# Grouped cross-attention layers: a pair of scores and its exponential in another place, mean squares on another engine and in another tile

## The chip, the cores and the metric

The kernel runs on one core of a Trainium2 chip. The metric is the device time in microseconds (us) of the whole kernel; lower is better. The core's engines run side by side, each through its own program in order, and wait for each other by semaphores: PE (TensorE) multiplies matrices, DVE (VectorE), ACT (ScalarE) and POOL (GpSimd) work element by element, SP issues the DMAs.

## The reference

Four cross-attention layers follow each other on x, of 8 batches x 512 tokens x 512 channels. Layer 0 has 16 heads of 64, a bias on some columns of the logits, and no norm. The three layers that the change touches, the grouped layers, do this (8 batches of 512 tokens; the context `cond` has 512 rows of 1024):

```python
inv = rsqrt(mean(x * x, axis=-1) + 1e-5)          # RMS norm of each token
q = (x * inv * norm_w) @ wq                       # 16 heads of 32
k = cond @ wk; v = cond @ wv                      # 4 heads of keys and values
scores = einsum("btgrd,bsgd->bgrts", q, k) / sqrt(32)
attn = softmax(scores, axis=-1)
out = x + (einsum("bgrts,bsgd->btgrd", attn, v)) @ wo
```

## The kernel before, in words

`project_contexts` computes keys and values of all layers, `attention_layers` runs layer 0, and `grouped_layers` (line numbers from about 1440 to 2273) the other three. All 24 pairs of layer and batch (`it`, called a batch here) run through one pipeline, and each batch has four tiles (`t` = 0 to 3), one for each group of four heads that share keys; a tile holds all 512 tokens, the tokens in the free dimension.

A tile on PE consists of: 16 `maximum` matmuls, which compute scores in another orientation only to get each row's largest (they run 22 matmuls ahead of their tile, so up to two tiles earlier); `project_q` of the tile three ahead (12 matmuls in three parts of high and low halves); `turn`, which transposes the maxima of the next tile; eight pairs of `scores(n)`, n = 0 to 7, which add the negative maximum by an extra row of the operand; `outputs(kt)`, four quarters of probabilities times values, two of them in the next tile; `denominators` of the tile before; and a quarter of `project_out` of an earlier batch. The order of these is written out by hand in `batch` of the tensor block.

The other engines follow: DVE reduces each `maximum` (`reduce_max`, line 1961), normalises outputs (`normalise`, 2002), makes the low halves of x (`split_x`, 1971) and of weights (`rest_wo`, `rest_wq`), and turns and inverts denominators. ACT does the exponentials (1828), copies the turned maxima into the queries' extra row (`shift`, 1819, in two halves of two copies) and rounds to high halves. POOL adds up probabilities (`sum_probs`, 1720 and 1722) and makes low halves of queries and outputs (`rest_q`, 1727; `rest_output`, 1731). In front of each tile POOL's program has `leave_port`: it waits until DVE has finished operations that read two operands from SBUF (normalise, split_x, rest_*, the additions of squares).

Who waits for whom around the border of two tiles: `scores(n)` writes the PSUM banks that `exponential(n-2)` reads, two banks alternate; `scores(0)` of the next tile also waits for `shift(0)`, which waits for `turn`. `maximum(i)` writes the bank that the reduction of `i-2` has read.

The mean squares of x for batch `it+2`: ACT squares x in t=1 (`squares`, 1797); DVE adds the four quarters in t=2 (`add_squares`, 1924 and 1926); ACT rounds the sum (`round_squares`, 1801) and DVE takes the low half in t=3 (`rest_squares`, 1930); PE sums over the partitions in t=3 with two matmuls by ones (`sum_squares`, 2101 and 2102) into the bank of the outputs, DVE transposes the result (`turn_squares`, 1936), scales and inverts it (`invert_mean_square`, 1941 and 1943). In t=0 of the next batch ACT takes the root (`inv_rms`, 1805, which needs another activation table, so a table load stands before and after it), and DVE spreads it (`spread_roots`, 1948). In the border lines of PE's program that the change touches, the end of a tile reads:

```python
maximum(it, t, 11)
outputs(it, t, 1, par)
turn(*at(it, t + 1))
maximum(it, t, 12)
scores(it, t, 6)
maximum(it, t, 13)
scores(it, t, 7)
maximum(it, t, 14)
maximum(it, t, 15)
```

Of the kernel before, what the change touches and what calls it, by code (L numbers as in the profile page):

```python
# [1443 lines left out]
def grouped_layers(nc, name, x_out, k_scratch, v_scratch, wq, wo, shared, norm_w):  # L1444
# [9 lines left out]
    SQ = 5  # L1454
# [7 lines left out]
    with ExitStack() as mem:  # L1462
# [238 lines left out]
        def _(pool):  # L1701
# [11 lines left out]

            def sum_probs(it, t, n):
                g, hp = tile_no(it, t), n % (H // 2)
                wait(pool, summed, g * SUMS + max(n - H + 1, 0))
                pool.wait_ge(exped, g * NS + n + 1)
                if n >= NS - H // 2:
                    pool.wait_ge(pv, (g + 1) * KT)
                    pool.tensor_tensor(probs[:, n], sums[:, hp], probs[:, n], ALU.add).then_inc(summed, 1)  # L1720
                else:
                    pool.tensor_tensor(sums[:, hp], (probs if n < H else sums)[:, hp], probs[:, n], ALU.add)\  # L1722
                        .then_inc(summed, 1)
# [10 lines left out]
            def leave_port(it, t):  # L1734

                wait(pool, normed, tile_no(it, t) - 1)
                if t == 0 and it > 0 and there(it, T):
                    pool.wait_ge(x_split, (it + 1) * CK + 2)
                if t == 1:
                    if there(it, T):  # L1740
                        pool.wait_ge(x_split, (it + 2) * CK)
                        where(pool, it, it % 2, B - 1, lambda: pool.wait_ge(w_split, 2 * (it // B) + 3))
                    where(pool, it, it % 2, 1, lambda: pool.wait_ge(w_split, 2 * (it // B) + 2))
                if t == 2 and there(it, 2 * T):
                    pool.wait_ge(sq_step, (it + 2) * SQ + 3)
                if t == 3 and there(it, 2 * T):
                    pool.wait_ge(sq_step, (it + 3) * SQ)

            def batch(it, par):
                for t in range(T):  # L1750
                    leave_port(it, t)
                    if there(it, t - 1):
                        sum_probs(*at(it, t - 1), 6)
                        sum_probs(*at(it, t - 1), 7)
                    if there(it, t - 2):
                        rest_output(*at(it, t - 2), par if t >= 2 else 1 - par)
                    sum_probs(it, t, 2)
                    sum_probs(it, t, 3)
                    if there(it, t + AHEAD):
                        rest_q(*at(it, t + AHEAD))  # L1760
                    sum_probs(it, t, 4)
                    sum_probs(it, t, 5)

# [13 lines left out]
        def _(act):  # L1777
# [62 lines left out]
            def batch(it, par):  # L1840
                for t in range(T):
# [10 lines left out]
                    if t == (1 if it == 0 else 0) and there(it, T):  # L1852
                        inv_rms(it + 1)
                    exponential(it, t, 2)
                    exponential(it, t, 3)
                    if isinstance(it, int) and it == 0 and t == 0:
                        round_squares(1)
                    if there(it, t + AHEAD):
# [10 lines left out]
                    if t == 2 and there(it, 2 * T):  # L1869
                        round_squares(it + 2)  # L1870
                        round_x(it + 2, 1)
                    if t == 0 and there(it, T):
                        round_x(it + 1, 3)
                        where(act, it, par, B - 1, lambda: round_wq(it // B + 1))
                    if there(it, t + 1):
                        shift(*at(it, t + 1), 0)
                    exponential(it, t, 6)
# [18 lines left out]
        def _(dve):  # L1896
# [21 lines left out]
            def inverted(it, t):  # L1918

                return min(it + 2 + (t == T - 1), N)  # L1920

            def add_squares(n):
                dve.wait_ge(sq_step, n * SQ + 1)
                dve.tensor_tensor(sq[:, 0:2, :], sq[:, 0:2, :], sq[:, 2:4, :], ALU.add).then_inc(sq_step, 1)  # L1924
                dve.wait_ge(sq_step, n * SQ + 2)
                dve.tensor_tensor(sq[:, 0, :], sq[:, 0, :], sq[:, 1, :], ALU.add).then_inc(sq_step, 1)  # L1926

            def rest_squares(n):
                dve.wait_ge(sq_step, (n + 1) * SQ - 1)
                dve.tensor_tensor(sq_lo[:, :], sq[:, 0, :], as_f32(sq_hi[:, :]), ALU.subtract).then_inc(sq_step, 1)  # L1930

            def turn_squares(n, from_bank):
                dve.wait_ge(ssum_done, n + 1)
                if n > 1:
                    dve.wait_ge(recip_made, (n - 2) * T + T - 2)
# [78 lines left out]
            def batch(it, par):  # L2014
                first = isinstance(it, int) and it == 0
                for t in range(T):
# [11 lines left out]
                    if t == 2 and there(it, 2 * T):  # L2028
                        add_squares(it + 2)
                    if t == 3 and there(it, 2 * T):  # L2030
                        split_x(it + 2, 0)
                        rest_squares(it + 2)
# [3 lines left out]
                    if t == T - 1 and there(it, 2 * T):  # L2036
                        turn_squares(it + 2, OUTB)
                    maximum(it, t, 4)
                    if t == T - 1 and there(it, 2 * T):
                        invert_mean_square(it + 2)  # L2040
# [3 lines left out]
                    if t == 0 and first:  # L2044
                        add_squares(1)
# [3 lines left out]
                    if t == 0 and first:  # L2049
                        rest_squares(1)  # L2050
# [41 lines left out]
        def _(pe):  # L2092
# [69 lines left out]
            def outputs(it, t, kt, par):  # L2162
# [3 lines left out]
                if kt == 0:  # L2166
# [3 lines left out]
                    if t == T - 1 and there(it, 2 * T):  # L2170
                        pe.wait_ge(ms_turned, it + 3)
# [43 lines left out]
            def batch(it, par):  # L2215
                for t in range(T):
# [9 lines left out]
                    if t == T - 1 and there(it, 2 * T):  # L2226
                        pe.wait_ge(out_taken, tile_no(it, t))
                        sum_squares(it + 2, OUTB)
# [23 lines left out]
                    maximum(it, t, 11)  # L2252
                    outputs(it, t, 1, par)
                    turn(*at(it, t + 1))
                    maximum(it, t, 12)
                    scores(it, t, 6)
# [87 lines left out]
```

## Time and profile before

| | us |
|---|---|
| three runs, median | 4072.68 |
| three runs, lowest and highest | 4070.07, 4073.19 |
| the profiled execution | 4072.36 |
| its span, from first to last instruction | 4070.5 |

The mean granted clock of TensorE is 0.986 of full speed. In the profile a line such as L1961 is line 1961 of the kernel; `x1536` is a count of instructions; a timeline row gives start and length in us and, in brackets, how long the engine had been idle before it and which instruction released it. A pair of scores is two matmuls, so two instructions stand in one row. Matmuls are pipelined: each lasts about 0.4 us, and a new one begins about every 0.23 us, so the distance between starts tells more than the length. The grouped layers fill the second half of the span; the rows below are of batches 8 and 9 of 24, ordinary ones, and of the last tiles.

### The profile page before, as it was taken

Reading aid. Unit: us, or ns where it says so; the run is one execution under the profiler, and the core shown is the slowest. Engines: PE = TensorE matmul, PEld = TensorE weight load, DVE = VectorE, ACT = ScalarE, POOL = GpSimd, SP = SyncE. Lnnn points to the kernel's source line nnn. Section 1 sums busy time; section 2 is a strip of 40 time slices with the busy share of each in tenths; the row PEclk is TensorE's granted clock in tenths of the full one; section 3 lists DMA queues with packets and bytes.
Section 4 is the critical chain, followed back from the end, with each engine's and each line's share of the span. In section 5 each row is a group of like instructions: output and inputs, shape, how many; then the busy total and the mean of one; then the engine's idle time right before and its main releaser. Section 6 shows DMA issues by size and latency. Waiting matters only on the chain. (4 is left out here: it accounts for less than half of the span.)

```text
span 4070.5 us, 51441 instructions
## 1 busy us (share of the span) xinstructions
PE 3938.8 (97%) x18678; PEld 2624.8 (64%) x18678; DVE 2358.8 (58%) x3500; ACT 2020.4 (50%) x2632; POOL 2249.1 (55%) x1101
## 2 busy tenths in 40 slices
PE   9999999998999999999979999999999999999998
PEld 7888888886566656666544555555555555555554
DVE  3221210011755576556637777777777777777775
ACT  3111221121544454444527667766676666666664
POOL 0000000001655575556637888888888888788887
PEclk9999999998999999999979999999999999999999
DMA  5333522233645554555423333333233333333322
GB/s 186 130 136 132 171 97 85 77 116 90 162 124 137 136 140 130 137 134 128 127 70 88 88 88 91 103 96 102 84 104 90 91 107 97 90 93 97 94 78 67
DMA packets 312791, 446.96 MB, mean 110 GB/s; under 512 B 44728, under 2 KB 116408, under 8 KB 312552
## 3 DMA queue, kind: packets, MB, share of 16 engines
q1 hardware_dynamic: 312552, 443.84, 38.5%
q8 instruction: 141, 2.31, 0.2%
q14 instruction: 98, 0.80, 0.1%
HBM read 215.07 MB, written 102.77 MB: 78 GB/s over the span
## 5 line engine op out<-in xcount | busy, mean ns | idle before, releaser
L1961 DVE TENSOR_REDUCE a_max_cols<-a_ps 128x1 f32<-128x512 f32 x1536 | 1028.2, 684 | 235.1 <-PE a_ps L2126 225.3
L1828 ACT ACTIVATE a_probs<-a_ps 128x1024 f32<-128x1024 f32 x768 | 774.8, 1025 | 452.1 <-PE a_ps L2158 447.0
L2126 PE MATMUL a_ps<-a_k_ops,a_q_ops 96*128 96x512 f32 x1536 | 661.1, 432 | 38.4 <-DVE a_max_cols L1961 21.3
L1720 POOL TENSOR_TENSOR a_probs<-a_sums,a_probs 128x1024 f32<-128x1024 f32 x192 | 456.0, 2396 | 322.4 <-DVE x_lo L1971 85.8
L807 POOL MEMSET a_ident<- 128x128 f32 x1 | 0.2, 206 | 974.6 <-issue 974.6
L2158 PE MATMUL a_ps<-a_q_ops,a_k_ops 128*128 128x512 f32 x1536 | 492.7, 402 | 22.7 <-ACT a_probs L1828 22.7
L1047 DVE TENSOR_REDUCE a_max_cols<-a_ps 128x1 f32<-128x512 f32 x512 | 340.8, 688 | 273.6 <-PE a_ps L1211 273.5
L2126 PEld LDWEIGHTS a_ps<-a_k_ops,a_q_ops 96*128 96x128 f32 x1536 | 292.7, 191 | 317.0 <-issue 146.0
L1722 POOL TENSOR_TENSOR a_sums<-a_probs 128x1024 f32<-128x1024 f32 x192 | 456.5, 2397 | 12.8 <-ACT a_probs L1828 12.7
L1722 POOL TENSOR_TENSOR a_sums<-a_sums,a_probs 128x1024 f32<-128x1024 f32 x192 | 454.1, 2385 | 2.8 <-ACT a_probs L1828 2.7
L2174 PE MATMUL a_ps<-a_probs,a_v 128*32 128x512 f32 x3072 | 390.3, 603 | 0.6 <-ACT a_probs L1828 0.6
L303 DVE TENSOR_TENSOR cp_c_lo<-cp_raw,cp_c_hi 128x1024 fp32r<-128x1024 f32 x64 | 78.4, 1226 | 524.8 <-ACT cp_c_hi L247 524.7
L2158 PEld LDWEIGHTS a_ps<-a_q_ops,a_k_ops 128*128 128x128 f32 x1536 | 285.2, 191 | 99.7 <-issue 50.1
L958 ACT ACTIVATE a_probs<-a_ps 128x1024 f32<-128x1024 f32 x256 | 262.4, 1027 | 154.7 <-PE a_ps L1236 125.9
L830 POOL TENSOR_TENSOR a_sums<-a_probs 128x1024 f32<-128x1024 f32 x64 | 152.7, 2386 | 331.9 <-ACT a_probs L958 331.9
L830 POOL TENSOR_TENSOR a_sums<-a_sums,a_probs 128x1024 f32<-128x1024 f32 x128 | 303.2, 2369 | 10.0
L1819 ACT ACTIVATE a_q_ops<-a_ps 1x512 fp32r<-1x512 f32 x384 | 226.1, 589 | 157.2 <-PE a_ps L2149 147.4
L411 PE MATMUL cp_ps<-cp_w_hi,cp_c_lo 128*128 128x512 f32 (+1 forms) x768 | 284.9, 371 | 0.0
L411 PE MATMUL cp_ps<-cp_w_lo,cp_c_hi 128*128 128x512 f32 (+1 forms) x768 | 284.9, 371 | 0.0
L411 PE MATMUL cp_ps<-cp_w_hi,cp_c_hi 128*128 128x512 f32 (+1 forms) x768 | 284.8, 371 | 0.0
L392 PE MATMUL cp_ps<-cp_c_hi,cp_w_hi 128*128 128x512 f32 x704 | 275.1, 391 | 8.7 <-DVE cp_w_lo L297 8.6
L1236 PE MATMUL a_ps<-a_q_ops,a_k_ops 128*128 128x512 f32 x1024 | 281.5, 397 | 1.6 <-ACT a_probs L958 1.2
(157 smaller groups left out, 7190.3 us busy)
## 6 DMA issues: line engine op xcount, KB each, us to landing
a_k_ops<-k_scratch SPq DMA_DIRECT2D x192, 256.0 KB, 4.4
a_q_ops<-a_qn_hi SPq DMA_DIRECT2D x768, 64.0 KB, 2.0
k_scratch<-cp_out SPq DMA_DIRECT2D x88, 512.0 KB, 2.8
cp_raw<-in_ctx_t SPq DMA_DIRECT2D x64, 512.0 KB, 4.0
a_q_ops<-a_qn_hi SPq DMA_DIRECT2D x256, 128.0 KB, 2.3
x_raw<-out_t SPq DMA_DIRECT2D x25, 1024.0 KB, 7.3
a_q_ops<-a_qn_lo SPq DMA_DIRECT2D x384, 64.0 KB, 2.0
a_x_res<-out_t SPq DMA_DIRECT2D x92, 256.0 KB, 3.1
```

The lines of the kernel that those rows point to most:

```text
L392: done = pe.matmul(ps[:, m % BANKS, :], w[:, k, n * P:(n + 1) * P], c[par][:, k, :], start=(k == 0 and i == 0), stop=(k == KC - 1 and i == 2))
L411: done = pe.matmul(ps[:, v_bank(n), 0:w], c[par][:, k, t * P:(t + 1) * P], v[:, k, c0:c0 + w], start=(k == 0 and i == 0), stop=(k == KC - ...
L830: pool.tensor_tensor(sums[:, hp], (probs if i == 1 else sums)[:, hp], probs[:, n], ALU.add)\
L1047: dve.tensor_reduce(max_cols[:, t % 2, col:col + 1], bank(max_bank(p)), AX.X, ALU.max, negate=True).then_inc(reduced, 1)
L1236: last = pe.matmul(bank(2 * (n % 2) + j), k_ops[:, s, k_head(h), p, kt * P:(kt + 1) * P], q_ops[:, s, h, p, :], start=(p == 0), stop=(p == ...
L1720: pool.tensor_tensor(probs[:, n], sums[:, hp], probs[:, n], ALU.add).then_inc(summed, 1)
L1722: pool.tensor_tensor(sums[:, hp], (probs if n < H else sums)[:, hp], probs[:, n], ALU.add)\
L1828: act.activation(probs[:, n], ps[:, 2 * (n % 2):2 * (n % 2) + 2, :], ACT.Exp).then_inc(exped, 1)
L1961: dve.tensor_reduce(max_cols[:, t % 2, col:col + 1], bank(b), AX.X, ALU.max, negate=True)\
L2126: pe.matmul(bank(b), q_ops[0:SHIFT, s, h, q * P:(q + 1) * P], k_ops[0:SHIFT, s, :], start=True, stop=True).then_inc(smax, 1)
L2158: last = pe.matmul(bank(2 * (n % 2) + j), k_ops[:, s, kt * P:(kt + 1) * P], q_ops[:, s, 2 * hp + j, :], start=True, stop=True)
L2174: last = pe.matmul(ps[h * d:(h + 1) * d, OUTB, :], v[:, par, kt, t * d:(t + 1) * d], probs[:, kt * (H // 2) + h // 2, h % 2, :], start=(kt ...
```

## The change

On PE, `scores(6)` and `maximum(12)` stand before `outputs(1)` and `turn`. On ACT, exponential 6 stands before the first half of `shift`. The three additions of squares and the low half of their sum move from DVE to POOL, as four instructions of 128x512: the first at the end of POOL's t=1, the next two in t=2 before `sum_probs(2)`, the last at the end of t=3. `round_squares` moves on ACT from t=2 to t=3. `sum_squares`, `turn_squares` and `invert_mean_square` move from t=3 to t=0 of the next batch, where `inv_rms`, now after exponential 2, waits for them in the same tile. POOL's `leave_port` loses its waits for the additions, and in t=3 waits for `split_x` instead. The first batch has its own places for these.

```diff
--- before.py
+++ after.py
@@ -1451,7 +1451,7 @@
     N, G = L * B, L * B * T
     scale = d ** -0.5
     SUMS = (KT - 1) * (H // 2)
-    SQ = 5
+    SQ = CK + 2
     LEAD = M + 6
     XQ = CK + 2
     LAG = T + 1
@@ -1711,6 +1711,15 @@
             pool.memset(as_f32(k_ops[SHIFT:P, :, :]), 1.0).then_inc(consts, 1)
             pool.wait_ge(consts, 3)
 
+            def sum_squares(n, quarters=range(1, CK)):
+                for k in quarters:
+                    pool.wait_ge(sq_step, n * SQ + k)
+                    pool.tensor_tensor(sq[:, 0, :], sq[:, 0, :], sq[:, k, :], ALU.add).then_inc(sq_step, 1)
+
+            def rest_squares(n):
+                pool.wait_ge(sq_step, (n + 1) * SQ - 1)
+                pool.tensor_tensor(sq_lo[:, :], sq[:, 0, :], as_f32(sq_hi[:, :]), ALU.subtract).then_inc(sq_step, 1)
+
             def sum_probs(it, t, n):
                 g, hp = tile_no(it, t), n % (H // 2)
                 wait(pool, summed, g * SUMS + max(n - H + 1, 0))
@@ -1741,10 +1750,8 @@
                         pool.wait_ge(x_split, (it + 2) * CK)
                         where(pool, it, it % 2, B - 1, lambda: pool.wait_ge(w_split, 2 * (it // B) + 3))
                     where(pool, it, it % 2, 1, lambda: pool.wait_ge(w_split, 2 * (it // B) + 2))
-                if t == 2 and there(it, 2 * T):
-                    pool.wait_ge(sq_step, (it + 2) * SQ + 3)
                 if t == 3 and there(it, 2 * T):
-                    pool.wait_ge(sq_step, (it + 3) * SQ)
+                    pool.wait_ge(x_split, (it + 2) * CK + 1)
 
             def batch(it, par):
                 for t in range(T):
@@ -1754,12 +1761,22 @@
                         sum_probs(*at(it, t - 1), 7)
                     if there(it, t - 2):
                         rest_output(*at(it, t - 2), par if t >= 2 else 1 - par)
+                    if isinstance(it, int) and it == 0 and t == 0:
+                        sum_squares(1)
+                    if t == 2 and there(it, 2 * T):
+                        sum_squares(it + 2, range(2, CK))
                     sum_probs(it, t, 2)
+                    if isinstance(it, int) and it == 0 and t == 0:
+                        rest_squares(1)
                     sum_probs(it, t, 3)
                     if there(it, t + AHEAD):
                         rest_q(*at(it, t + AHEAD))
                     sum_probs(it, t, 4)
                     sum_probs(it, t, 5)
+                    if t == 1 and there(it, 2 * T):
+                        sum_squares(it + 2, range(1, 2))
+                    if t == 3 and there(it, 2 * T):
+                        rest_squares(it + 2)
 
             for t in range(AHEAD):
                 rest_q(0, t)
@@ -1849,12 +1866,14 @@
                     exponential(it, t, 1)
                     if isinstance(it, int) and it == 0 and t == 0:
                         squares(1)
-                    if t == (1 if it == 0 else 0) and there(it, T):
+                    if t == 1 and it == 0:
+                        inv_rms(1)
+                    exponential(it, t, 2)
+                    if t == 0 and it > 0 and there(it, T):
                         inv_rms(it + 1)
-                    exponential(it, t, 2)
-                    exponential(it, t, 3)
                     if isinstance(it, int) and it == 0 and t == 0:
                         round_squares(1)
+                    exponential(it, t, 3)
                     if there(it, t + AHEAD):
                         round_q(*at(it, t + AHEAD))
                     exponential(it, t, 4)
@@ -1867,14 +1886,15 @@
                     if t == 1 and there(it, 2 * T):
                         squares(it + 2)
                     if t == 2 and there(it, 2 * T):
+                        round_x(it + 2, 1)
+                    if t == 3 and there(it, 2 * T):
                         round_squares(it + 2)
-                        round_x(it + 2, 1)
                     if t == 0 and there(it, T):
                         round_x(it + 1, 3)
                         where(act, it, par, B - 1, lambda: round_wq(it // B + 1))
+                    exponential(it, t, 6)
                     if there(it, t + 1):
                         shift(*at(it, t + 1), 0)
-                    exponential(it, t, 6)
                     exponential(it, t, 7)
                     if there(it, t + 1):
                         shift(*at(it, t + 1), 1)
@@ -1917,22 +1937,12 @@
 
             def inverted(it, t):
 
-                return min(it + 2 + (t == T - 1), N)
-
-            def add_squares(n):
-                dve.wait_ge(sq_step, n * SQ + 1)
-                dve.tensor_tensor(sq[:, 0:2, :], sq[:, 0:2, :], sq[:, 2:4, :], ALU.add).then_inc(sq_step, 1)
-                dve.wait_ge(sq_step, n * SQ + 2)
-                dve.tensor_tensor(sq[:, 0, :], sq[:, 0, :], sq[:, 1, :], ALU.add).then_inc(sq_step, 1)
-
-            def rest_squares(n):
-                dve.wait_ge(sq_step, (n + 1) * SQ - 1)
-                dve.tensor_tensor(sq_lo[:, :], sq[:, 0, :], as_f32(sq_hi[:, :]), ALU.subtract).then_inc(sq_step, 1)
+                return min(it + 2, N)
 
             def turn_squares(n, from_bank):
                 dve.wait_ge(ssum_done, n + 1)
                 if n > 1:
-                    dve.wait_ge(recip_made, (n - 2) * T + T - 2)
+                    dve.wait_ge(recip_made, (n - 1) * T - 1)
                 dve.transpose(turned_cols(), bank(from_bank)).then_inc(ms_turned, 1)
 
             def invert_mean_square(n):
@@ -2025,29 +2035,23 @@
                         where(dve, it, par, 1, lambda: rest_wo(it // B))
                         if there(it, T):
                             where(dve, it, par, B - 1, lambda: rest_wq(it // B + 1))
-                    if t == 2 and there(it, 2 * T):
-                        add_squares(it + 2)
                     if t == 3 and there(it, 2 * T):
                         split_x(it + 2, 0)
-                        rest_squares(it + 2)
                     maximum(it, t, 1)
                     maximum(it, t, 2)
                     maximum(it, t, 3)
-                    if t == T - 1 and there(it, 2 * T):
-                        turn_squares(it + 2, OUTB)
+                    if t == 0 and not first and there(it, T):
+                        turn_squares(it + 1, OUTB)
                     maximum(it, t, 4)
-                    if t == T - 1 and there(it, 2 * T):
-                        invert_mean_square(it + 2)
+                    if t == 0 and not first and there(it, T):
+                        invert_mean_square(it + 1)
                     if t == 1 and first:
                         spread_roots(1)
                     maximum(it, t, 5)
-                    if t == 0 and first:
-                        add_squares(1)
                     if there(it, t + AHEAD):
                         take_q(*at(it, t + AHEAD))
                     maximum(it, t, 6)
                     if t == 0 and first:
-                        rest_squares(1)
                         turn_squares(1, FB)
                     turn_denominators(*at(it, t - 1))
                     maximum(it, t, 7)
@@ -2167,8 +2171,8 @@
                     if t == 0:
                         pe.wait_ge(v_in, (it + 1) * DMA)
                     wait(pe, out_taken, g)
-                    if t == T - 1 and there(it, 2 * T):
-                        pe.wait_ge(ms_turned, it + 3)
+                    if t == 0 and it > 0 and there(it, T):
+                        pe.wait_ge(ms_turned, it + 2)
                 pe.wait_ge(exped, g * NS + (kt + 1) * (H // 2))
                 for h in range(H):
                     last = pe.matmul(ps[h * d:(h + 1) * d, OUTB, :], v[:, par, kt, t * d:(t + 1) * d],
@@ -2223,9 +2227,9 @@
                     maximum(it, t, 2)
                     project_q(*at(it, t + AHEAD), range(1))
                     maximum(it, t, 3)
-                    if t == T - 1 and there(it, 2 * T):
+                    if t == 0 and it > 0 and there(it, T):
                         pe.wait_ge(out_taken, tile_no(it, t))
-                        sum_squares(it + 2, OUTB)
+                        sum_squares(it + 1, OUTB)
                     project_q(*at(it, t + AHEAD), range(1, 2))
                     scores(it, t, 2)
                     maximum(it, t, 4)
@@ -2250,10 +2254,10 @@
                     project_out(it, t, par, 2)
                     project_out(it, t, par, 3)
                     maximum(it, t, 11)
+                    scores(it, t, 6)
+                    maximum(it, t, 12)
                     outputs(it, t, 1, par)
                     turn(*at(it, t + 1))
-                    maximum(it, t, 12)
-                    scores(it, t, 6)
                     maximum(it, t, 13)
                     scores(it, t, 7)
                     maximum(it, t, 14)
```

## Rows read from the trace of the kernel before

**Rows 1.** The page, parts 1 and 2: engines' busy time; POOL in 40 slices.
```profile
PE 3938.8 (97%) x18678; PEld 2624.8 (64%) x18678; DVE 2358.8 (58%) x3500; ACT 2020.4 (50%) x2632; POOL 2249.1 (55%) x1101
...
POOL 0000000001655575556637888888888888788887
```

**Rows 2.** Timeline of PE, t=3 into t=0: start, length, line, [idle <-releaser].
```profile
2842.19 1.06 PE L2174 MATMUL a_ps<-a_probs,a_v 128*32 128x512 f32 x8
2843.18 0.66 PE L2149 MATMUL a_ps<-a_ident,a_max_cols 128*128 128x128 f32 x4
...
2844.38 0.40 PE L2126 MATMUL a_ps<-a_k_ops,a_q_ops 96*128 96x512 f32 x1
...
2845.07 0.97 PE L2126 MATMUL a_ps<-a_k_ops,a_q_ops 96*128 96x512 f32 x2
2846.25 0.70 PE L2158 MATMUL a_ps<-a_q_ops,a_k_ops 128*128 128x512 f32 x2 [0.20 <-ACT a_probs L1828]
```

**Rows 3.** Timeline of ACT, the same border of tiles.
```profile
2843.88 1.19 ACT L1819 ACTIVATE a_q_ops<-a_ps 1x512 fp32r<-1x512 f32 x2 [2.43 <-PE a_ps L2149]
2845.09 1.94 ACT L1828 ACTIVATE a_probs<-a_ps 128x1024 f32<-128x1024 f32 x2
```

**Rows 4.** Timeline of DVE, the same border, and the end of t=0.
```profile
2844.11 2.68 DVE L1961 TENSOR_REDUCE a_max_cols<-a_ps 128x1 f32<-128x512 f32 x4 [0.76 <-PE a_ps L2126]
...
2864.95 0.70 DVE L1948 STREAM_TRANSPOSE a_inv<-a_inv_col 128x512 f32<-128x512 f32 x1
```

**Rows 5.** Timeline of PE: starts of tiles, and stalls, of one batch.
```profile
2806.24 0.70 PE L2158 MATMUL a_ps<-a_q_ops,a_k_ops 128*128 128x512 f32 x2 [0.19 <-ACT a_probs L1828]
...
2811.01 0.49 PE L2126 MATMUL a_ps<-a_k_ops,a_q_ops 96*128 96x512 f32 x1
...
2826.17 0.70 PE L2158 MATMUL a_ps<-a_q_ops,a_k_ops 128*128 128x512 f32 x2 [0.20 <-ACT a_probs L1828]
2826.71 0.39 PE L2126 MATMUL a_ps<-a_k_ops,a_q_ops 96*128 96x512 f32 x1
...
2865.78 0.70 PE L2158 MATMUL a_ps<-a_q_ops,a_k_ops 128*128 128x512 f32 x2 [0.20 <-ACT a_probs L1828]
```

**Rows 6.** Timeline of DVE at the start of t=2.
```profile
2807.81 0.68 DVE L2002 TENSOR_TENSOR a_stage<-a_out_raw,a_stage 128x512 f32<-128x512 f32 x1
...
2809.66 0.69 DVE L1926 TENSOR_TENSOR a_sq<-a_sq 128x512 f32<-128x512 f32 x1
```

**Rows 7.** Timeline of POOL, from the middle of t=1 to the next t=0.
```profile
2800.98 1.30 POOL L1727 TENSOR_TENSOR a_qn_lo<-a_qf,a_qn_hi 128x512 fp32r<-128x512 f32 x1
2802.23 4.74 POOL L1722 TENSOR_TENSOR a_sums<-a_sums,a_probs 128x1024 f32<-128x1024 f32 x2
2810.49 4.75 POOL L1720 TENSOR_TENSOR a_probs<-a_sums,a_probs 128x1024 f32<-128x1024 f32 x2 [3.51 <-DVE a_sq L1926]
...
2822.41 4.70 POOL L1722 TENSOR_TENSOR a_sums<-a_sums,a_probs 128x1024 f32<-128x1024 f32 x2
...
2849.25 4.75 POOL L1720 TENSOR_TENSOR a_probs<-a_sums,a_probs 128x1024 f32<-128x1024 f32 x2 [2.82 <-DVE a_x_more_lo L1971]
```

**Rows 8.** Timelines of DVE and POOL, near the end of the kernel.
```profile
4023.59 2.36 DVE L2002 TENSOR_TENSOR a_stage<-a_out_raw,a_stage 128x512 f32<-128x512 f32 x1
...
4023.02 5.14 POOL L1722 TENSOR_TENSOR a_sums<-a_sums,a_probs 128x1024 f32<-128x1024 f32 x2
```

**Rows 9.** Timelines of PE and DVE in t=3; line 1941: least/median/longest ns.
```profile
2830.86 0.39 PE L2101 MATMUL a_ps<-a_sq_hi,a_ones_r 128*128 128x512 f32 x1
...
2834.61 0.25 DVE L1943 RECIPROCAL a_ms_col<-a_ms_col 128x16 f32<-128x16 f32 x1
...
L1941 DVE TENSOR_SCALAR a_ms_col<-a_cols x24: 165/1040/1312, 2083.0 to 3881.1; 128x16 f32<-128x16 f32 x24
```

**Rows 10.** Timeline of ACT in t=0.
```profile
2851.23 1.28 ACT L1805 ACT_TABLE_LOAD   x1
...
2854.05 1.94 ACT L1828 ACTIVATE a_probs<-a_ps 128x1024 f32<-128x1024 f32 x2
```

## Prediction

> **What bounds the kernel now.** The change lies in the grouped layers, so I read the page's engine table first: PE is busy 97% of the span; POOL, at 55%, stands at eight tenths and more in the slices of the second half, where these layers run [rows 1]. A busy share says little about one stage, so next comes the timeline of PE at the border of two tiles [rows 2]. A tile's start is its `scores(0)`. Between matmuls PE advances without a hole; only at the border does it stand. `maximum(14)` begins at 2845.07, its successor `maximum(15)` ends at 2846.04, and the next tile's `scores(0)` begins at 2846.25, 0.20 us after that and released by ACT. Uninterrupted, a maximum and a pair of scores take 0.70 us (2844.38 to 2845.07), so `scores(0)` could have come at about 2845.55. Some 0.7 us per border is lost.
>
> ACT's timeline says to whom [rows 3]: the turn ends, two copies of `shift(0)` run 2843.88 to 2845.06, then exponentials 6 and 7. Each takes about 1.0, so exponential 6 ends near 2846.11, and `scores(0)` follows 0.14 later, because it overwrites the bank that exponential 6 reads. DVE is the second limit [rows 4]: four reductions run back to back from 2844.11, 0.69 each; `maximum(15)` needs the bank of 13, whose reduction, the second, ends at 2845.50, and so cannot start before 2845.55.
>
> The starts of successive tiles [rows 5] give the periods: 19.93 us for t=2 (2806.24 to 2826.17), 20.08 for t=3 (to 2846.25), 19.53 for t=0 (to 2865.78). t=2 has one stall of its own: `maximum(3)` at 2811.01, 4.77 after the start, because DVE's two additions of squares hold it after the normalisation, until 2810.35 [rows 6]. t=3 carries the two matmuls of `sum_squares`.
>
> **The change part by part.** The sum is made against the profiled execution, 4072.36 us (span 4070.5), 0.3 below the median of 4072.68.
>
> *Scores 6 and exponential 6 earlier.* Nothing is added on PE: `scores(6)` and `maximum(12)` move ahead of the second quarter of values, so turn moves 0.70 later, from 2843.18 to 2843.88 [rows 2]. Exponential 6 now runs while PE multiplies the values. The copies follow the turn at 2844.58 and end at 2845.76 (1.19 for two [rows 3]). With the same 0.14, `scores(0)` comes at 2845.91. `maximum(13)` keeps its place, so DVE's limit stays: `maximum(15)` at 2845.55, `scores(0)` one maximum later (a third of 0.70, and more after a stall), 2845.8 to 2845.9. Both limits agree: 0.34 us per border, 95 borders: **-32.8 us**. What is late next is DVE. Bounds: 0.1 (the turn held back) to 0.41 (no wait left but DVE's), -9.5 to -39.
>
> *Border from t=0 to t=1.* There `spread_roots`, 0.70 [rows 4], stands between reductions 13 and 14. Reduction 13 ends at 2845.50 in the clock of [rows 2], the transpose near 2846.1, reduction 14 near 2846.7. The next tile's `maximum(0)` needs it and would otherwise come 0.54 after 2845.91, at 2846.45 (0.54 is the distance from 2826.17 to 2826.71 [rows 5]). The stall, with restarting, gives the border's gain back: 0.35 in 23 batches, **+8.0**. Bounds 0 and +9.
>
> *DVE's squares go.* The stall of t=2 (19.93 against 19.53, 0.4) goes: 22 batches, **-9.0**. The subtraction of t=3 goes too, hidden before. `sum_squares`, two matmuls of 0.23, only moves from t=3 to t=0: 0.
>
> *The same work on POOL.* Three additions and a subtraction of 128x512. POOL's subtraction of that shape takes 1.30 [rows 7], started 1.25 apart; I take 1.28 and call it c. POOL's own program of a tile takes 16.62 (2810.49 to 2827.11) of 19.5, and before the change its slack and its waits covered all of it. What c costs is not POOL's time but the port. One row shows it: DVE's normalisation, usually 0.68 [rows 6], took 2.36 from 4023.59, while POOL's sum that began at 4023.02 and another, 5.14 for both, were running [rows 8]: it ended about 0.55 after the first of them (2.37 long, half of the 4.74 of [rows 7]). So a DVE operation with two SBUF inputs that meets a running POOL operation ends 0.55 after that. The Trainium skill (SBUF — State Buffer, Who interferes with whom) has this as a rule: a DVE instruction with two SBUF inputs and a GpSimd instruction that reads SBUF contend, and whichever starts first keeps the port for its whole instruction. By the rule, as by that row, the terms below stand; costed at the usual 0.68 each, the next term would be 0.
>
> Follow POOL through a batch; times are after the tile's start. t=1 ended 0.73 into t=2 (2802.23 + 4.74 against 2806.24 [rows 5, 7]); with tiles 0.34 shorter, 1.07. Then comes the first addition, to 2.35. The normalisation is ready 1.57 after the start (2807.81 [rows 6]), waits, and ends at 2.90: later than the usual 2.25, earlier than the 4.11 of the additions today, so no stall. POOL's next program starts at 3.03 (2.99 in the undisturbed t=0 [rows 2, 7]), takes 16.62 and two additions with their chained wait (2.6), and ends at 22.25, 3.1 into t=3. Now the normalisation of t=3 meets sum 5, ends at 3.65, and the split of x behind it at 4.25. Today an end at 4.11 cost 0.4; so 0.55 here, 22 batches: **+12.1**. In t=3 POOL starts at 4.4, ends at 22.3 with the last subtraction, 2.55 into t=0; normalisation and split there end at 3.7, inside the 3.8 that costs nothing. In general the stall of t=3 is 3c - 3.3: bounds 0 (c = 1.1) to 1.8 (c = 1.7), 0 to +40.
>
> *Mean squares a tile later.* The chain runs `sum_squares`, transpose, scale, reciprocal; in t=3 it began 4.69 after the start (2830.86) and ended at 8.69 (2834.61 + 0.25) [rows 5, 9]. In t=0 it now ends on ACT's path: `inv_rms` waits there with exponential 3 behind it. Table load, root and table load take 2.82 (2851.23 to 2854.05 [rows 10]), so exponential 3 ends near 12.7. PE needs it for `scores(5)`, about 13.5 into t=0 with `sum_squares` before it. Cost 0, covered by some 0.6; bounds 0 and 0.7 a batch (+15). Sum 3 on POOL waits for exponential 3 too, but POOL has that slack in t=0.
>
> *Other edits.* No DMA is issued more or less often; `rest_q` in t=2 ends about 1.1 later, and its loads are needed a tile later. The first batch has an order of its own, and in two batches the casts of new weights now stand before exponential 6 and the copies: together -2 to +4, taken as +1.
>
> Sum: -32.8 + 8.0 - 9.0 + 12.1 + 1 = -20.7, so **4072.4 - 20.7 = 4051.7 us**, 4052.
>
> **The rivals.** *A, the port is not met:* POOL's short operations are nearer to 1.1, or DVE gets in between two of them. For it: 1.25 from start to start. Against it: sum 5 itself, a long one, spans the moment. The +12.1 falls away and half of the +8.0: 4036.
>
> *B, the wait only changes its owner:* the copies, 0.70 later, hold `scores(0)` nearly as long, gain 0.1. Against it: ACT is idle before the copies in [rows 3]. Longer tiles give POOL room, so the port's 12.1 and most of the 8.0 go as well: -9.5 - 9.0 + 2.3 + 1 = -15, 4057.
>
> *C, slower by the port:* the meetings cost both sides. In [rows 8] POOL's pair took 5.14, not 4.75, when DVE got in between; at 0.4 more per short operation, c = 1.68, the stall of t=3 is 1.7 and t=0 gets one of 0.45. That is 1.6 more per batch, +35: 4087. It decides from c = 1.5, where the whole gain is gone. Against it: the short operations are not interrupted if DVE waits.
>
> *D, ACT held by the mean squares:* the scaling of 128x16 took 165 ns at the least, 1040 in the median [rows 9], and so waits for something other than its own work. If in t=0 it is released one POOL operation later, 1.25, `scores(5)` stalls 0.65 in 22 batches, +14: 4066, no change. The Trainium skill (the same section) states that tensor_scalar can enter the two-port mode and then contends with GpSimd; the duration of these rows agrees.
>
> **How the numbers follow.** Forecast 0.5, A 0.2, B 0.08, C 0.1, D 0.12. A measurement of this kernel can tell some 0.2%, 8 us, from no change: below 4064.5 is faster, above 4080.8 slower. Forecast, A and B are faster, with a little of the forecast's spread lost to "same"; D is "same"; C is slower: 0.74, 0.15, 0.11. The range reaches from below A (a border gain of 0.41 adds -6) to past D, with C outside: 4030 to 4074.
>
> **What would show it.** In the profile after: tiles of t=2 at about 19.2, t=3 near 19.75, t=0 near 19.7, t=1 near 19.5; ACT's copies after exponential 6, and `scores(0)` released by the copies; normalisations of over 0.68 in t=2, t=3 and t=0, and POOL's additions at about 1.3. Wrong would be: `scores(5)` of t=0 waiting on ACT (D), `maximum(3)` of t=3 over 1 us late (C), normalisations all of 0.68 (A), a period of t=2 near 19.5 (B).

## The result, and the profile after

The changed kernel takes 4050.61 us (median of five runs, 4049.48 to 4051.62), against 4072.68: a ratio of 0.9948 with a 95% interval of 0.9933 to 0.9962. The forecast was 4052.0. The profiled execution took 4049.48, its span 4047.7, so 22.8 less than the span before.

In ordinary batches (no new weights; batches 2 to 6, 8, 10 to 14, 16, 18 to 21) the mean distance between the starts of successive tiles, read from PE's timeline as in [rows 5], is this, in us:

| | t=0 | t=1 | t=2 | t=3 | batch |
|---|---|---|---|---|---|
| before | 19.51 | 19.58 | 19.94 | 20.08 | 79.11 |
| forecast | 19.7 | 19.5 | 19.2 | 19.75 | 78.15 |
| after | 19.94 | 19.57 | 19.12 | 19.79 | 78.41 |

These sixteen batches give 11.3 of the 22.8. Four batches with new weights give 5.1, the first 2.9, the last two 2.4, the second loses 0.4. The first tile of the grouped layers starts 1.6 earlier, which no edit explains: no edit of this document acts ahead of it, and in the profiled executions of all its kernels it starts anywhere between 2120.8 and 2125.3.

The page's busy times after, and POOL's slices:

```profile
PE 3924.1 (97%) x18678; PEld 2620.8 (65%) x18678; DVE 2365.0 (58%) x3431; ACT 2032.5 (50%) x2632; POOL 2363.0 (58%) x1193
...
POOL 0000000000755575557538899889889988898987
```

POOL has 92 instructions and 114 us more than in [rows 1] (1.24 each), while DVE, with 69 instructions fewer, is busy 6 us longer: part of its busy time is now waiting for POOL, as the rows of the port below show.

The border of two tiles after (timelines of PE and of ACT, t=3 into t=0; columns as in [rows 2]):

```profile
2918.56 1.07 PE L2178 MATMUL a_ps<-a_probs,a_v 128*32 128x512 f32 x8
2919.56 0.65 PE L2153 MATMUL a_ps<-a_ident,a_max_cols 128*128 128x128 f32 x4
...
2920.75 0.99 PE L2130 MATMUL a_ps<-a_k_ops,a_q_ops 96*128 96x512 f32 x2
2921.57 0.65 PE L2162 MATMUL a_ps<-a_q_ops,a_k_ops 128*128 128x512 f32 x2
```

```profile
2918.44 1.03 ACT L1845 ACTIVATE a_probs<-a_ps 128x1024 f32<-128x1024 f32 x1 [0.78 <-PE a_ps L2162]
2920.25 1.18 ACT L1836 ACTIVATE a_q_ops<-a_ps 1x512 fp32r<-1x512 f32 x2 [0.78 <-PE a_ps L2153]
2921.46 1.02 ACT L1845 ACTIVATE a_probs<-a_ps 128x1024 f32<-128x1024 f32 x1
```

Exponential 6 now runs under the values, and the copies follow the turn at once. From `maximum(14)` to the next `scores(0)` it is 0.82 (2920.75 to 2921.57), where it was 1.18 (2845.07 to 2846.25 in [rows 2]), and PE shows no idle time before it. The copies end at 2921.43, 0.14 before `scores(0)`: it no longer waits for ACT.

At the border of t=0 and t=1 the stall came that the forecast had priced (timelines of DVE and PE):

```profile
2941.04 0.70 DVE L1958 STREAM_TRANSPOSE a_inv<-a_inv_col 128x512 f32<-128x512 f32 x1
2941.66 1.94 DVE L1971 TENSOR_REDUCE a_max_cols<-a_ps 128x1 f32<-128x512 f32 x3
```

```profile
2941.52 0.65 PE L2162 MATMUL a_ps<-a_q_ops,a_k_ops 128*128 128x512 f32 x2
2942.37 0.50 PE L2130 MATMUL a_ps<-a_k_ops,a_q_ops 96*128 96x512 f32 x1 [0.20 <-DVE a_max_cols L1971]
```

The port, in t=2 and t=3 of batch 10, which start at 2961.09 and 2980.21 (timeline of POOL, then of DVE, then of PE):

```profile
2957.76 4.73 POOL L1731 TENSOR_TENSOR a_sums<-a_sums,a_probs 128x1024 f32<-128x1024 f32 x2
2962.44 1.29 POOL L1717 TENSOR_TENSOR a_sq<-a_sq 128x512 f32<-128x512 f32 x1
2964.36 4.77 POOL L1729 TENSOR_TENSOR a_probs<-a_sums,a_probs 128x1024 f32<-128x1024 f32 x2 [0.63 <-DVE a_stage L2012]
...
2970.31 2.66 POOL L1717 TENSOR_TENSOR a_sq<-a_sq 128x512 f32<-128x512 f32 x2
...
2978.90 4.72 POOL L1731 TENSOR_TENSOR a_sums<-a_sums,a_probs 128x1024 f32<-128x1024 f32 x2
```

```profile
2962.61 1.66 DVE L2012 TENSOR_TENSOR a_stage<-a_out_raw,a_stage 128x512 f32<-128x512 f32 x1
...
2981.74 2.43 DVE L2012 TENSOR_TENSOR a_stage<-a_out_raw,a_stage 128x512 f32<-128x512 f32 x1
2984.10 0.68 DVE L1981 TENSOR_TENSOR x_lo<-x_raw,x_hi 128x512 fp32r<-128x512 f32 x1
```

```profile
2985.43 0.50 PE L2130 MATMUL a_ps<-a_k_ops,a_q_ops 96*128 96x512 f32 x1 [0.64 <-DVE a_max_cols L1971]
```

The normalisation of t=2 meets POOL's first addition, that of t=3 meets sum 5, which ends at 2983.62, and they end 0.54 and 0.55 after what they meet: 2964.27 after 2963.73, 2984.17 after 2983.62. Of the 96 normalisations of the changed kernel 63 take over 0.8 us, and 61 of these end 0.55 after a POOL operation, so this is the rule here and no accident of two rows. In t=2 the delay is free; in t=3 the split behind it ends at 2984.78, 4.57 after the start, and PE stands 0.64 before `maximum(3)`. In t=0 the normalisation takes 1.58, which costs nothing either.

What the forecast had at nothing is the mean square in t=0 (timelines of DVE, POOL, PE and ACT; t=0 starts at 2921.57):

```profile
2928.94 1.25 DVE L1951 TENSOR_SCALAR a_ms_col<-a_cols 128x16 f32<-128x16 f32 x1
2930.23 0.25 DVE L1953 RECIPROCAL a_ms_col<-a_ms_col 128x16 f32<-128x16 f32 x1
...
2930.94 0.67 DVE L1966 TENSOR_TENSOR a_qf<-a_ps,a_inv 128x512 f32<-128x512 f32 x1
```

```profile
2925.41 4.75 POOL L1729 TENSOR_TENSOR a_probs<-a_sums,a_probs 128x1024 f32<-128x1024 f32 x2 [1.29 <-DVE x_lo L1981]
```

```profile
2930.55 1.07 PE L2178 MATMUL a_ps<-a_probs,a_v 128*32 128x512 f32 x8
2931.72 1.06 PE L2195 MATMUL a_ps<-a_probs,a_ones 128*32 128x512 f32 x8
```

```profile
2929.14 1.28 ACT L1822 ACT_TABLE_LOAD   x1
...
2932.04 1.02 ACT L1845 ACTIVATE a_probs<-a_ps 128x1024 f32<-128x1024 f32 x1
```

The scaling of 128x16 elements lasts until 2930.19, 0.03 after POOL's pair of sums (2930.16). q is taken behind it, until 2931.61, and the denominators start 0.11 later: 1.17 after the values, where 0.88 is the distance when nothing holds them (rows in experiment 6). The denominators have to wait for the taking of q, because their bank is the one from which q is taken. On ACT the table load starts at 2929.14, before the reciprocal does, and exponential 3 ends at 2933.06, 11.5 into the tile; PE shows no wait for it.

### The profile page after: what moved, and what is told of

Same layout as the page of the kernel before. It is cut to its first block and busy times, and to the rows that moved or that the text cites. A ratio compares the mean times of both kernels' runs of the same rounds, so it can differ in the third digit from the quotient of the medians.

```text
span 4047.7 us, 51486 instructions
## 1 busy us (share of the span) xinstructions
PE 3924.1 (97%) x18678; PEld 2620.8 (65%) x18678; DVE 2365.0 (58%) x3431; ACT 2032.5 (50%) x2632; POOL 2363.0 (58%) x1193
## 5 line engine op out<-in xcount | busy, mean ns | idle before, releaser
L1845 ACT ACTIVATE a_probs<-a_ps 128x1024 f32<-128x1024 f32 x768 | 786.3, 1024 | 489.1 <-PE a_ps L2162 481.0
L958 ACT ACTIVATE a_probs<-a_ps 128x1024 f32<-128x1024 f32 x256 | 262.3, 1026 | 153.5 <-PE a_ps L1236 125.7
L392 PE MATMUL cp_ps<-cp_c_lo,cp_w_hi 128*128 128x512 f32 x704 | 274.9, 391 | 0.0
```

The lines of the kernel that those rows point to most:

```text
L392: done = pe.matmul(ps[:, m % BANKS, :], w[:, k, n * P:(n + 1) * P], c[par][:, k, :], start=(k == 0 and i == 0), stop=(k == KC - 1 and i == 2))
L1845: act.activation(probs[:, n], ps[:, 2 * (n % 2):2 * (n % 2) + 2, :], ACT.Exp).then_inc(exped, 1)
```

## The experiments

Times are medians over the runs; the kernel before had medians of 4071.47, 4071.95 and 4072.18 beside them, so a difference of about 1 us cannot be told from nothing.

**1. Only the new order on PE and ACT.** The kernel before, with these two edits alone:

```diff
                     maximum(it, t, 11)
+                    scores(it, t, 6)
+                    maximum(it, t, 12)
                     outputs(it, t, 1, par)
                     turn(*at(it, t + 1))
-                    maximum(it, t, 12)
-                    scores(it, t, 6)
...
+                    exponential(it, t, 6)
                     if there(it, t + 1):
                         shift(*at(it, t + 1), 0)
-                    exponential(it, t, 6)
```

> Only the new order on PE and ACT; the mean squares as before. Border theory (the gain is the border of two tiles; the moved mean squares give back through the port what they save): 4047 us, 4044 to 4050, at or below the whole change; tiles t=0 19.2, t=2 19.6 with its old stall, t=3 19.7, every normalisation of ordinary batches 0.68. Rival (the moved squares carry a good part of the gain): 4058 to 4063. Rival (the wait only changes its owner): 4063 or more.

Measured: 4041.64, ratio 0.9924 (0.9910 to 0.9937), below the range of the border theory and faster than the whole change by 9. Tiles 19.11, 19.58, 19.53, 19.67. The border gives 0.40 and not 0.34 (t=0: 19.51 to 19.11), t=1 gains nothing, t=2 keeps its stall. So the moved mean squares cost the whole change about 9 us.

**2. Only the mean squares moved.** The whole change with the order at the border put back.

> Only the mean squares moved; PE's and ACT's order at the border as before. Border theory: tiles are long enough that POOL ends sooner, so the stall of t=2 goes and a stall of 0.1 in t=3 and of 0.2 in t=0 come: 4068 us, 4063 to 4072. Rival (the moved squares carry a good part of the gain): 4058 to 4062.

Measured: 4063.42, ratio 0.9979 (0.9970 to 0.9988), just inside the border theory's range, at its lower end. Tiles 19.99, 19.59, 19.53, 19.69: t=2 loses its stall, t=0 gains 0.02 on top of the 0.46 that `sum_squares` brings, t=3 keeps 0.16 over 19.53 (normalisation of 1.67 in it). The stall of 0.2 in t=0 that the border theory expected did not come. The profiled execution was the fastest of the eleven, 4059.72, and gains 12.6: the ordinary batches give 5.2; the rest lies mainly in the first batch (3.1), in those with new weights (4.8) and at the start (1.9). Of the 4.8 two tiles make up 2.9, and these ran at a higher granted clock than in the kernel before (last section). Alone the move is worth some 8 us; beside the new border it costs about 9, because in shorter tiles POOL's program ends later against the moment when DVE needs the port: the normalisation of t=3 takes 1.67 here and 2.43 in the whole change.

**3. The two halves of the order, each alone.** PE's edit alone, then ACT's edit alone, on the kernel before.

> Only PE's new order (scores 6 ahead of the values); ACT still copies before exponential 6; mean squares as before. Border theory (turn is 0.7 later, the copies wait for it, exponential 6 waits behind them although its scores are long there): the next scores(0) comes 0.7 later than before, ordinary t=0 19.5 to 20.2, 95 borders, 4138 us, 4120 to 4145. Rival (PE's order alone brings the gain): 4041 to 4048.

> Only ACT's new order (exponential 6 ahead of the copies); PE still makes scores 6 behind turn; mean squares as before. Border theory (ACT now waits for scores 6, which come 0.7 after turn, and then has the same three operations to do): ordinary t=0 19.5 to 20.2, 4138 us, 4120 to 4145. Rival (ACT's order alone brings the gain, or the three operations take the same in either order): 4041 to 4073.

Measured: 4134.72 and 4126.03, one run each; ordinary t=0 20.21 and 20.16. PE's border, with what released it, first with PE's edit alone, then with ACT's alone:

```profile
2979.45 0.69 PE L2158 MATMUL a_ps<-a_q_ops,a_k_ops 128*128 128x512 f32 x2 [0.89 <-ACT a_probs L1828]
```

```profile
2974.87 0.73 PE L2158 MATMUL a_ps<-a_q_ops,a_k_ops 128*128 128x512 f32 x2 [0.80 <-ACT a_q_ops L1819]
```

Both expectations came in. With PE's edit alone `scores(0)` waits for exponential 6 behind the late copies, with ACT's alone for the copies behind the late exponential 6. Each half makes the kernel slower, by 63 and 54 us, and only both together make it faster: ACT must have exponential 6 behind it when the turn comes, and for that its scores must have come first.

**4. POOL's short operations one to a tile.**

```diff
                     if t == 2 and there(it, 2 * T):
-                        sum_squares(it + 2, range(2, CK))
+                        sum_squares(it + 2, range(2, 3))
+                    if t == 3 and there(it, 2 * T):
+                        sum_squares(it + 2, range(3, CK))
...
-                    if t == 3 and there(it, 2 * T):
-                        rest_squares(it + 2)
```

and `rest_squares(it + 1)` behind `leave_port` in t=0.

> The whole change with POOL's four short operations one to a tile: second addition in t=2, third in t=3, the subtraction at the start of t=0 behind POOL's wait for the port. Port theory: POOL ends about 2.05 after the start of t=3 instead of 3.4, the stall of t=3 goes (19.73 to 19.2), 4038 us, 4036 to 4042. Rival (the late maximum(3) of t=3 has another cause than the port, or POOL's total load is what counts): 4049 to 4052.

Measured: 4049.57, no gain: the expectation missed. But t=3 fell to 19.11 as the port theory says, with a normalisation of 1.07 instead of 2.43:

```profile
2982.57 1.07 DVE L2014 TENSOR_TENSOR a_stage<-a_out_raw,a_stage 128x512 f32<-128x512 f32 x1
```

And t=0 rose from 19.94 to 20.52. Its rows (DVE, POOL, PE):

```profile
2929.13 1.86 DVE L1953 TENSOR_SCALAR a_ms_col<-a_cols 128x16 f32<-128x16 f32 x1
```

```profile
2926.20 4.76 POOL L1729 TENSOR_TENSOR a_probs<-a_sums,a_probs 128x1024 f32<-128x1024 f32 x2
```

```profile
2932.52 1.07 PE L2197 MATMUL a_ps<-a_probs,a_ones 128*32 128x512 f32 x8 [0.71 <-issue]
```

t=0 starts at 2921.84 here. With the subtraction ahead of them POOL's sums end 9.12 into the tile (2930.96) instead of 8.59, the scaling of the mean square again 0.03 behind (2930.99), q is taken later, and PE stands 0.71 before the denominators. What t=3 gained went to the same port one tile on.

**5. `spread_roots` one reduction earlier**, ahead of `maximum(13)` instead of behind it.

> The whole change with spread_roots one reduction earlier on DVE, between maxima 12 and 13, where DVE is idle 0.85. Border theory: t=1 starts without its stall of 0.3 before values: t=0 and t=1 together 0.35 shorter in 23 batches, 4042 us, 4040 to 4045. Rival (reduction 13 or the copies hold that border anyway): 4049 to 4052.

Measured: 4043.02, ratio 0.9930 (0.9916 to 0.9943), as the border theory had it; t=1 19.10, the other three tiles as in the whole change. The transpose fits into idle time of DVE.

**6. The inversion behind the taking of q.**

```diff
-                    if t == 0 and not first and there(it, T):
-                        invert_mean_square(it + 1)
...
                         take_q(*at(it, t + AHEAD))
+                    if t == 0 and not first and there(it, T):
+                        invert_mean_square(it + 1)
```

> The whole change with the scaling and inversion of the mean square behind the taking of q on DVE in t=0. Theory of the late q (in t=0 the scaling waits for POOL's running sum, q is taken late, and the denominators on PE wait for it): the denominators of t=0 lose their 0.29 stall, t=0 falls from 19.93 to 19.6, 4044 us, 4042 to 4047. Rival (denominators wait for POOL's sums): 4050 to 4052. Rival (ACT's root then comes too late for exponential 3 and PE waits at scores 5): over 4053.

Measured: 4043.74, ratio 0.9933 (0.9919 to 0.9947); t=0 19.63. The denominators follow the values by 0.88 again:

```profile
2928.98 1.06 PE L2178 MATMUL a_ps<-a_probs,a_v 128*32 128x512 f32 x8
2929.86 1.04 PE L2195 MATMUL a_ps<-a_probs,a_ones 128*32 128x512 f32 x8
```

So it was q, and not POOL's sums, that held them. The 6.9 us of the medians are not all this wait: in the profiled executions, 5.7 apart, the sixteen ordinary batches give 4.6, and the same two tiles as in experiment 2 give 3.2 by a higher granted clock (the other places lose 2). The 0.31 of t=0 is the surer number.

**7. One more short operation on POOL in t=2.**

```diff
                         sum_squares(it + 2, range(2, CK))
+                        pool.wait_ge(sq_step, (it + 2) * SQ + CK)
+                        pool.tensor_tensor(sq[:, 1, :], sq[:, 2, :], sq[:, 3, :], ALU.add)
```

> The whole change with one more addition of 128x512 on POOL in t=2, into a part of the squares that is no longer read. Port theory: POOL ends 1.28 later in t=3, the normalisation there waits that much longer, t=3 grows from 19.73 to 21.0, 22 batches: 4079 us, 4074 to 4084; t=2 stays 19.12. Rival (POOL has slack, 16.6 of work in a tile of 19.1, and the operation is hidden): 4050 to 4053.

Measured: 4079.42, ratio 1.0019 (1.0010 to 1.0029). t=3 is 20.98, 1.19 longer for 1.28 more work, t=2 19.12 as in the whole change. The normalisation of t=3:

```profile
2994.01 3.57 DVE L2014 TENSOR_TENSOR a_stage<-a_out_raw,a_stage 128x512 f32<-128x512 f32 x1
```

3.57 instead of 2.43. A short operation that lies within POOL's idle time by count of busy microseconds costs almost its full length on PE, through the port. This is the slope behind rival C of the prediction, at a dose that was chosen.

**8. All three remedies (4, 5 and 6 together)**, and the same with the first two batches left as in the whole change.

> The whole change with the short operations of POOL one to a tile, spread_roots one reduction earlier, and the inversion behind the taking of q. If the three stalls (t=3 by the port, border of t=0 and t=1, late q in t=0) are what the change still loses and they are separate: t=0 19.6, the other tiles 19.1, 4018 us, 4014 to 4024. Rival (they cover each other, so that the next wait takes their place): 4030 or more.

> As the run with all three remedies, but batches 0 and 1 keep the places of the whole change, because there POOL is still late from the start and the second batch lost 3.3 us (t=0 23.1 instead of 19.8). If that is all that was lost: 4020 us, 4017 to 4023. Rival (batch 1 pays the same a tile later): 4023 to 4026.

Measured: 4023.74, ratio 0.9880 (0.9865 to 0.9895), tiles 19.60, 19.19, 19.14, 19.11; and 4022.69, ratio 0.9880 (0.9863 to 0.9896). The first lies at the upper end of its range. The separate gains, 7.6 and 6.9 by experiments 5 and 6 and 15 for the stall of t=3 (0.68 in 22 batches), would give 4021; respacing now pays, since the scaling no longer stands ahead of q. The difference lies mainly in the second batch, which takes 88.11 here and 84.43 in the whole change. With the first two batches left alone it takes 84.58, but the first takes 0.8 more, and of the 3.3 expected about 1 shows in the medians: inside their spread, so whether leaving them alone helps stays open. Both beat the whole change by over 26 us.

**9. The new order with `spread_roots` earlier, mean squares as before.**

> Only the new order on PE and ACT, mean squares as before, with spread_roots one reduction earlier. Border theory: the start of t=1 loses its stall, t=1 19.58 to 19.1 in ordinary batches: 4041.6 less 0.45 in 20 batches, 4032 us, 4030 to 4036. Rival (the splits of x hold t=1 in any case): 4040 to 4043.

Measured: 4033.63, ratio 0.9905 (0.9890 to 0.9920); t=1 19.12. Ten microseconds slower than experiment 8, so once the three waits are gone POOL does pay as the place for the mean squares: t=2 19.14 against 19.53.

## Why the prediction was right

*Border, -32.8.* Right in mechanism, a little too small: 0.40 per border in experiment 1, so 95 times that is -38. The forecast still had `scores(0)` released by the copies; the rows show PE not waiting before it, and 0.40 is near the bound of 0.41 that the prediction gave for no wait left but DVE's. When `scores(0)` does not wait, its second matmul follows after 0.25, not 0.31. That only both halves together do it was in the working (turn 0.70 later, exponential 6 under the values); experiment 3 shows it.

*t=0 to t=1, +8.0.* Right: experiment 5 gets 7.6 back, 0.47 in each ordinary batch where 0.35 was forecast for every one.

*Squares of DVE, -9.0.* Right: t=2 is 19.12 after and 19.53 in experiment 1, 0.41 in 22 batches.

*Port in t=3, +12.1.* Right in mechanism: the normalisation ends 0.55 after POOL's operation, and POOL's program is nearly as late as was worked out (it ends 3.4 into t=3, forecast 3.1). The stall is 0.68 in the mean (19.79 against 19.11 in experiment 4), 15 us. Experiment 7 has the slope: the forecast's 1 us of tile for 1 us of POOL in t=2 measured 1.19 for 1.28. The Trainium skill (SBUF — State Buffer, Who interferes with whom) states that the one that comes second waits for the whole instruction of the first, for just these two kinds of operation; both meetings above agree, and 0.54 and 0.55 stand beside the 0.55 worked out from [rows 8].

*Mean squares a tile later, "Cost 0, covered by some 0.6".* This step of a prediction that was right in the sum failed. It looked at ACT alone, where the cover was even larger than worked out: the table load starts at once and not behind the wait, so exponential 3 ends at 11.5 and not at 12.7. The cost came on another way: the scaling waits for POOL's sum on the port, the taking of q stands behind it on DVE, and the denominators on PE wait for q's bank: 0.31 of t=0, some 7 us in 22 batches. Rival D had the scaling's wait and priced the wrong consumer. The kernel before paid a trace of it, in t=3: 20.08 is 19.53, 0.46 for `sum_squares` and 0.09 more, and there its denominators start 0.96 after the values, not 0.88.

*Other edits, +1.* Too dear: the first batch gave 2.9, most of it in one wait. Before, the additions on DVE ran into POOL's sums (2.71 for one that takes 0.69 in [rows 6]) and PE stood 5.86 before `sum_squares`; on POOL they run in its own idle time and PE stands 3.56. The row before, then the row after:

```profile
2137.45 0.77 PE L2101 MATMUL a_ps<-a_sq_hi,a_ones_r 128*128 128x512 f32 x1 [5.86 <-DVE a_sq_lo L1930]
```

```profile
2134.44 0.77 PE L2105 MATMUL a_ps<-a_sq_hi,a_ones_r 128*128 128x512 f32 x1 [3.56 <-POOL a_sq_lo L1721]
```

So 4052 against 4050.6 is in part luck: the gain of the border was put 5 too small and that of the other edits 4, while the mean squares were put 7 too cheap and the port 3. Put right, the four give 4053, so some 2 us stay unexplained; the earlier start of the first tile, 1.6, lies among them.

The rivals: A (port not met) is excluded by the rows of the normalisations, B (wait changes its owner) by experiment 1, C would be real at a larger dose (experiment 7), and D was right about the scaling's wait and wrong about who pays.

## What to carry to other kernels

Where two engines share a port, count not an engine's busy time but when its program of a period ends, against the moment when the other needs the port: 1.28 us that fitted into POOL's slack cost 1.19 us of PE. When an operation is moved, list everything that stands behind it on its engine and who waits for that, not just the consumer of its own result. Two reorderings on two engines can each be a loss alone and a gain together, so a chain across engines is tried whole.

## What the runs showed of the hardware that was not expected

A scaling of only 128x16 elements waits for POOL like a large operation: 1.25 us in the row of t=0 above, ending 0.03 after POOL's pair of sums, against 167 ns at the least. First line 1951 of the changed kernel, then the same line (1953) with all three remedies, where 21 of the 24 scalings begin in the last 0.22 us of a POOL sum and end 0.03 to 0.05 after it:

```profile
L1951 DVE TENSOR_SCALAR a_ms_col<-a_cols x24: 167/1261/1279, 2081.5 to 3880.6; 128x16 f32<-128x16 f32 x24
L1953 DVE TENSOR_SCALAR a_ms_col<-a_cols x24: 165/208/2199, 2082.3 to 3860.0; 128x16 f32<-128x16 f32 x24
```

The Trainium skill (SBUF — State Buffer, Who interferes with whom) states that tensor_scalar can enter the two-port mode and then contend with GpSimd; these rows agree. The reciprocal behind it, of the same size, began 0.11 after POOL's next operation (2930.23 against 2930.12), took 0.25 and did not wait for that operation, which ran for 1.28.

The tile after the casts of new weights (t=1 of batches 7 and 15) takes 21.7 to 22.1 us in some profiled executions and 23.2 to 23.6 in others (experiment 3 aside, whose tiles are all longer); experiment 4 has one of each, 21.72 in batch 7 and 23.22 in batch 15. Two windows over this tile, experiment 2 and the whole change (columns: us, busy time and instructions of each engine, granted clock, DMA):

```profile
2699.10:2721.20 22.10, 19.49 (x101) 11.55 (x101) 17.78 (x29) 13.71 (x17) 15.74 (x8) 1.00 0.42 125
```

```profile
2696.20:2719.50 23.30, 20.93 (x101) 12.74 (x102) 17.51 (x29) 13.75 (x17) 16.96 (x9) 0.93 0.45 124
```

The mean granted clock is 1.00 in one and 0.93 in the other: full speed (2.4 GHz) throughout, and a part of the tile at the lower level (1.2 GHz); in the whole change it is 0.51 between 2703.1 and 2706.5. What PE did before was the same in both: it stood 2.29 us ahead of the first product with the new weights, experiment 2 first, then the whole change:

```profile
2705.34 0.47 PE L2119 MATMUL a_ps<-x_hi,wq_hi 128*128 128x512 f32 x1 [2.29 <-issue]
```

```profile
2702.42 0.47 PE L2119 MATMUL a_ps<-x_hi,wq_hi 128*128 128x512 f32 x1 [2.29 <-issue]
```

After that the clock fell in one and not in the other. This is some 1.5 us a time, 3 us in a run, and limits what a single profile says of a microsecond or two here.
